# An opening of row products on TensorE: column tiles of 32, the shift carried through the taps as rows, one load queue, another stage order

**Profiler page.** The page is one execution under the profiler, slowest core; times in us unless marked ns, Lnnn a source line. Parts: engine busy times, 40 slices in busy tenths (PEclk is TensorE's granted clock), DMA queues, the critical chain, the costliest instruction groups (busy, mean ns, idle before and its releaser), DMA issues.

```text
span 509.3 us, 11073 instructions
## 1 busy us (share of the span) xinstructions
PE 457.3 (90%) x4116; PEld 289.5 (57%) x4148; DVE 355.2 (70%) x673; ACT 302.4 (59%) x974; POOL 268.7 (53%) x315
## 2 busy tenths in 40 slices
PE   3899999989999898899999999999998988775686
PEld 0586555645767755584767576656765744442332
DVE  4295868967997999679948696599789558425120
ACT  2272566856896976577776685768676647411100
POOL 4002254531353888387638754675668538447431
PEclk9768999988999999999999999999999999898779
DMA  8898134852276575643945664556447366641361
GB/s 324 278 308 324 37 89 100 234 126 42 42 138 133 124 156 127 135 106 63 186 88 143 123 107 104 125 104 138 105 84 139 70 125 107 109 118 44 59 104 41
DMA packets 144857, 65.03 MB, mean 128 GB/s; under 512 B 134690, under 2 KB 134946, under 8 KB 144420
## 3 DMA queue, kind: packets, MB, share of 16 engines
q1 hardware_dynamic: 143940, 61.16, 53.0%
q10 hardware_dynamic: 864, 3.16, 1.7%
HBM read 26.56 MB, written 4.19 MB: 60 GB/s over the span
## 4 chain that ended last, share of the span: by engine, by line
PE 56%; DVE 12%; POOL 9%; DMA 9%; issue 7%; ACT 3%; SPq 3%; POOLq 0%; ACTq 0%; DVEq 0%
PE F L942 13%; PE C L1034 13%; PE C L942 10%; PE S L1075 3%; PE W L1092 3%; PE F L971 3%; DMA xb<-in_x_dram 3%; DVE p L857 2%; DMA gT<-g 2%; PE W L942 2%; DVE qk L837 2%; POOL xb L583 2%; POOL prob L545 2%; PE S L1069 1%; POOL xb L540 1%
## 5 line engine op out<-in xcount | busy, mean ns | idle before, releaser
L1034 PE MATMUL C<-hT,cw 128*128 128x256 f16 x864 | 111.5, 280 | 0.4 <-DVE qk L837 0.4
L545 POOL TENSOR_TENSOR prob<-prob,rinv 128x1024 f32<-128x1024 f32 x32 | 61.8, 1931 | 70.4 <-DVE rinv L862 70.3
L1034 PEld LDWEIGHTS C<-hT,cw 128*128 128x128 f16 x864 | 83.7, 100 | 21.5 <-issue 4.4
L942 PE MATMUL F<-btw,gT 128*128 128x512 f16 x384 | 87.8, 386 | 7.5 <-DMA gT<-g 7.5
L667 ACT ACTIVATE prob<-S,nms 128x128 f32<-128x128 f32 x256 | 90.1, 378 | 6.5 <-DVE p L857 5.5
L638 ACT ACTIVATE qk<-C,bqk 128x256 f16<-128x256 f32 x128 | 52.6, 481 | 28.4 <-PE C L942 27.9
L942 PEld LDWEIGHTS F<-btw,gT 128*128 128x128 f16 x384 | 37.6, 100 | 53.6 <-DMA gT<-g 9.7
L837 DVE SCALAR_TENSOR_TENSOR qk<-C,bqk,qk 128x256 f16<-128x256 f32 x128 | 54.2, 472 | 8.4 <-ACT qk L638 8.2
L857 DVE SCALAR_TENSOR_TENSOR p<-prob,p 128x1024 f16<-128x1024 f32 x32 | 50.5, 1579 | 7.8 <-ACT p L676 7.6
L667 ACT ACTIVATION_READ_ACCUMULATOR prob<-S,nms 128x1 f32 x256 | 55.6, 217 | 0.0
L942 PE MATMUL F<-bsw,h 128*128 128x512 f16 x192 | 48.3, 405 | 8.0 <-DVE ob L936 7.8
(11 more groups left out here) (172 smaller groups left out, 757.0 us busy)
## 6 DMA issues: line engine op xcount, KB each, us to landing
xa<-in_x_dram SPq DMA_DIRECT2D x8, 512.0 KB, 4.3
xb<-in_x_dram SPq DMA_DIRECT2D x8, 512.0 KB, 5.0
out_dram<-xb SPq DMA_DIRECT2D x16, 256.0 KB, 2.2
wmb<-in_wmod_dram SPq DMA_DIRECT2D x1, 3072.0 KB, 18.2
raw<-in_cw_dram SPq DMA_DIRECT2D x3, 768.0 KB, 5.0
wma<-in_wmod_dram SPq DMA_DIRECT2D x4, 512.0 KB, 7.0
bt_raw<-in_btw_dram SPq DMA_DIRECT2D x2, 1024.0 KB, 8.2
cw_raw<-in_cw_dram ACTq DMA_DIRECT2D x2, 768.0 KB, 7.0
```

The source lines that it names most:

```text
L545: nc.gpsimd.tensor_tensor(prob[:], prob[:], rinv[:, i % 2].unsqueeze(2).broadcast_to([P, 8, P]), ALU.mult).then_inc(p_normal, 1)
L942: ins = nc.tensor.matmul(dst, stat(a), mov(b), start=first and i == 0, stop=last and i == 2)
L1034: ins = nc.tensor.matmul(bank_c[:, 0:CH], cw[:, i, a, c, tap, :], hT[:, j % 2, b, c, OWN - 1 + tap:OWN - 1 + tap + CH], start=step == 0, s ...
```

**Old kernel.**

| | us |
|---|---|
| median of 3 runs | 508.31 (507.48 to 512.79) |
| the profiled execution | 511.09, span 509.3 |

**Reference program.**

```python
mod = (_silu(L0_c) @ L0_wmod).reshape(L0_c.shape[0], 6, 1, -1)
sa, ca, ga, sb, cb, gb = (mod[:, i] for i in range(6))
ga = (2 * (ga >= 0) - 1) * jnp.maximum(jnp.abs(ga), 0.25)      # gb likewise
h = _layernorm(x, axis=-1) * (1 + ca) + sa
x = x + ga * attention(h)          # conv (3 taps) + conv_b, q k v, softmax in blocks of 128, wo, proj
h = _layernorm(x, axis=-1) * (1 + cb) + sb
x = x + gb * ffn(h)                # base_w, base_b, and the top 2 of 16 experts of rank 64
```

**Change tried.** The opening's products with few output rows are laid into column tiles of 32: the operand on the stationary side, the silu columns or the shift columns, is repeated to 32 columns (silw, shift), and products against different wide operands write different quarters of the partitions of one bank. Row 0 gives its two rows so, row 3 the three that were rows 3, 4 and 5, and fbias its four partial sums, which the later pick adds up. The shift goes through the taps the other way round: the raw conv weights are now the moving operand (384 columns a time), the result comes out as rows (vb:0:0), and a small selecting product turns the rows into columns (vb:0:1). The second chunk of x is loaded after wmod instead of before it, and the loads of the ScalarE queue move to SyncE's queue behind the transposes of chunks 0 and 1. SCHEDULE is another order of all stages, to the end of the kernel.

```diff
--- before.py
+++ after.py
@@ SCHEDULE
-        na:0:0 sil:0:0 nb:0:0 na:1:0 hs:0:0 row:0:0 halo:0:0 nb:1:0 cols:0:0 hs:1:0 sp:0:0 sp:0:1 vb:0:0 vb:0:1
-        c:0:3 sp:0:2 c:0:9 sp:0:5 c:0:9 sp:0:4 halo:1:0 c:0:9 sp:0:3 c:0:9 na:2:0 c:0:9 vb:0:2 c:0:9 sp:0:6 c:0:9
-        qk:0:1 c:0:6 qk:0:0 row:0:2 qk:0:5 qk:0:4 c:0:33 nb:2:0 c:0:3 pick:0:1 pick:0:0 qk:0:3 v:0:0 hs:2:0 s:0:0
-        m:0:0 na:3:0 qk:0:6 v:0:2 bias:0:0 row:0:3 c:1:6 e:0:0 c:1:6 s:0:1 nz:0:0 halo:2:0 c:1:3 pj:0:0 m:0:1 ph:0:0
-        c:1:6 qk:0:2 c:1:3 qk:0:7 c:1:12 e:0:1 row:0:4 c:1:3 pj:0:1 c:1:6 nz:0:1 c:1:3 nb:3:0 cols:0:1 qk:1:1 c:1:3
...
+        na:0:0 sil:0:0 halo:0:0 nb:0:0 hs:0:0 na:1:0 row:0:0 cols:0:0 nb:1:0 hs:1:0 sp:0:0 halo:1:0 sp:0:2 vb:0:0
+        c:0:15 sp:0:1 c:0:9 vb:0:1 sp:0:3 c:0:15 sp:0:4 c:0:15 sp:0:5 c:0:6 qk:0:2 c:0:12 qk:0:0 na:2:0 qk:0:5
+        sp:0:6 qk:0:1 row:0:2 c:0:15 nb:2:0 c:0:3 qk:0:4 c:0:15 pick:0:1 c:0:3 pick:0:0 hs:2:0 na:3:0 qk:0:7 qk:0:6
+        s:0:0 m:0:0 c:1:3 pj:0:0 c:1:3 e:0:0 row:0:3 c:1:3 halo:2:0 c:1:3 nz:0:0 c:1:9 qk:0:3 v:0:1 c:1:15 s:0:1
+        m:0:1 cols:0:1 ph:0:0 qk:1:1 qk:1:0 c:1:24 nb:3:0 c:1:3 e:0:1 pick:0:2 nz:0:1 c:1:3 pj:0:1 v:0:0 c:1:6 s:0:2
...
@@ -139,7 +138,8 @@
             k += 1
     CHI_USE = uses({"qk": 2, "v": 1})
     N_MOD = len(M_USE)
-    N_CONST, N_PICK = 9, 3
+    QUAD = 32
+    N_CONST, N_SEL = 9, 3
     C_COND = 3 + 3 * NC + 1
@@ -333,8 +337,8 @@
         SPLITS += [ffn_split(bsw, raw_bs, 1, (ld["raw"], 64), 0, 2), ffn_split(bsw, raw_bs, 1, (ld["raw"], 80), 2, 2),
                    ffn_split(arw, raw_ar, 1, (ld["raw"], 96))]
 
-        M_BANK = {("row", 0, 0): S[0][0], ("cols", 0, 0): W[0], ("vb", 0, 0): W[1], ("vb", 0, 1): F,
-                  ("vb", 0, 2): S[0][0], ("pick", 0, 0): S[0][1], ("pick", 0, 1): S[0][0], ("bias", 0, 0): W[0]}
+        M_BANK = {("row", 0, 0): S[0][0], ("cols", 0, 0): W[0], ("vb", 0, 1): W[1], ("pick", 0, 0): S[0][0],
+                  ("pick", 0, 1): S[0][1], ("bias", 0, 0): W[0]}
         w_bank = lambda stage: W[W_USE[stage] % len(W)]
         m_bank = lambda stage: M_BANK.get(stage, F)
 
@@ -379,10 +383,10 @@
                 sp.dma_start(xb[:, j % 2], xin[j + 2]).then_inc(ld_xb[j % 2], 16)
 
             wmod_v = wmod_in.rearrange("(k p) (m d) -> p k m d", p=P, m=6)
-            for i in range(2):
-                sp.dma_start(xa[:, i], xin[i]).then_inc(ld_xa[i], 16)
+            sp.dma_start(xa[:, 0], xin[0]).then_inc(ld_xa[0], 16)
             for c in range(DC):
                 sp.dma_start(wma[:, c, 0:2, :], wmod_v[:, c, 0:2, :]).then_inc(ld[f"wma{c}"], 16)
+            sp.dma_start(xa[:, 1], xin[1]).then_inc(ld_xa[1], 16)
             sp.dma_start(cw_raw[:, 0], cw_in[:, 0]).then_inc(ld["cw0"], 16)
             reload = []
             for stage in ORDER:
@@ -400,7 +404,12 @@
                         sp.dma_start_transpose(
                             hT[:, j % 2, :, :, OWN + b * P:OWN + (b + 1) * P].rearrange("p m c q -> p (m c) q"),
                             h16[:, b].rearrange("p m d -> p (m d)")).then_inc(h_moved[b], 16)
+                    if j == 0:
+                        for i in range(1, 3):
+                            sp.dma_start(cw_raw[:, i], cw_in[:, i]).then_inc(ld[f"cw{i}"], 16)
                     if j == 1:
+                        for i in range(3):
+                            sp.dma_start(pw_raw[:, i], pw_in[:, i]).then_inc(ld[f"pw{i}"], 16)
                         for i in range(2):
                             sp.dma_start(xa[:, i], xin[i + 2]).then_inc(ld_xa[i], 16)
                         sp.dma_start(wma[:, :, 2, :], wmod_v[:, :, 2, :]).then_inc(ld["ga"], 16)
@@ -411,7 +420,7 @@
                         for i in range(2):
                             sp.dma_start(xb[:, i], xin[i]).then_inc(ld_xb[i], 16)
                         sp.dma_start(wmb[:], wmod_v[:, :, 3:6, :]).then_inc(ld["wmb"], 16)
-                        sp.dma_start(bb_row[:], bb_in.rearrange("(a d) -> a d", a=1).broadcast_to([NB, D])
+                        sp.dma_start(bb_row[:], bb_in.rearrange("(a d) -> a d", a=1).broadcast_to([QUAD, D])
                                      ).then_inc(ld["bb"], 16)
                         sp.dma_start(ar_raw[:], ar_in).then_inc(ld["ar"], 16)
                     elif 2 <= j < NCH - 2:
@@ -450,8 +459,8 @@
                         sp.wait_ge(f_full, 2 * (j - 1) + n + 1)
                     sp.dma_start_transpose(gT[:, n].rearrange("p m c q -> p (m c) q"),
                                            g16[:].rearrange("p m k -> p (m k)")).then_inc(gt_moved[n], 16)
-                elif s == "row" and n == 5:
-                    sp.wait_ge(m_full, mod_by(("row", 3), ("row", 4), ("row", 5)))
+                elif s == "row" and n == 3:
+                    sp.wait_ge(m_full, M_USE["row", 0, 3] + 1)
                     sp.wait_ge(split_lo, split_by(6))
                     sp.dma_start(bs_raw[:], bsw_in).then_inc(ld["bs"], 16)
                     for g in range(2):
@@ -604,12 +614,6 @@
                         if j > 0:
                             act.wait_ge(h_moved[b], 16 * j)
                         nc.scalar.activation(h16[:, b, HI], xa[:, j % 2, b], ACT.Copy).then_inc(h_hi, 1)
-                    if j == 0:
-
-                        for n in range(1, 3):
-                            act.dma_start(cw_raw[:, n], cw_in[:, n]).then_inc(ld[f"cw{n}"], 16)
-                        for n in range(3):
-                            act.dma_start(pw_raw[:, n], pw_in[:, n]).then_inc(ld[f"pw{n}"], 16)
                 elif s == "c" and n[1] == STEPS - 1:
                     k, idx = bank(C_USE["c", j, n[0]])
                     act.wait_ge(c_full[k], idx + 1)
...
@@ -724,8 +728,15 @@
                 chain.inc(instruction)
                 dve.wait_ge(dve_chain, chain.k)
 
-            def clamp(g):
-                a, b = tmprow[:, 0], tmprow[:, 1]
+
+            wide = lambda t: t[:].rearrange("p k (i b) -> p k i b", b=NB)
+
+            def repeated(columns):
+                pairs = columns.rearrange("p (k b) -> p k b", k=DC)
+                return pairs.unsqueeze(2).broadcast_to([P, DC, QUAD // NB, NB])
+
+            def clamp(rows, at, to):
+                g, a, b = rows[at:to, :], tmprow[at:to, 0], tmprow[at:to, 1]
                 link(nc.vector.scalar_tensor_tensor(out=a, in0=g, scalar=-1.0, in1=g, op0=ALU.mult, op1=ALU.max))
                 link(nc.vector.tensor_scalar(b, g, 0.0, 2.0, ALU.is_ge, ALU.mult))
                 link(nc.vector.tensor_scalar(a, a, 0.25, None, ALU.max))
@@ -737,7 +748,8 @@
                     dve.wait_ge(sil_exp, 1)
                     link(nc.vector.tensor_scalar(silT[:, 2], silT[:, 1], 1.0, None, ALU.add))
                     link(nc.vector.reciprocal(silT[:, 1], silT[:, 2]))
-                    nc.vector.tensor_tensor(silT[:, 0], small[:, C_COND:], silT[:, 1], ALU.mult).then_inc(sil_done, 1)
+                    nc.vector.tensor_tensor(wide(silw), repeated(small[:, C_COND:]), repeated(silT[:, 1]), ALU.mult
+                                            ).then_inc(sil_done, 1)
                     nc.vector.tensor_scalar(bqk[:], small[:, 3:3 + 2 * NC], QK_SCALE, None, ALU.mult).then_inc(sil_done, 1)
                     bv = small[:, 3 + 2 * NC:3 + 3 * NC]
                     link(nc.vector.tensor_scalar(bv16[:, HI], bv, V_SCALE, None, ALU.mult))
@@ -762,40 +774,47 @@
                         nc.vector.tensor_tensor(h16[:, b, LO], xa[:, j, b], h16[:, b, HI], ALU.subtract).then_inc(h_lo, 1)
                 elif s == "row":
                     dve.wait_ge(m_full, M_USE[stage] + 1)
-                    dst = (ga_row if n == 2 else gb_row)[:] if n % 3 == 2 else row_ab[:, n % 3]
+                    dst = {0: row_ab, 2: ga_row, 3: row_cdg}[n]
+                    copied = nc.vector.tensor_copy(dst[:], m_bank(stage)[0:dst.shape[0], :])
                     if n == 0:
-                        nc.vector.tensor_copy(row_ab[:, 1], S[0][1][0:NB, :])
-                    copied = nc.vector.tensor_copy(dst, m_bank(stage)[0:NB, :])
-                    if n % 3 == 2:
+                        copied.then_inc(m_done, 1)
+                    else:
                         link(copied)
-                        clamp(dst).then_inc(m_done, 1)
-                    else:
-                        copied.then_inc(m_done, 1)
+                        clamp(dst, 0 if n == 2 else 2 * QUAD, dst.shape[0]).then_inc(m_done, 1)
                 elif s == "cols":
                     dve.wait_ge(m_full, M_USE[stage] + 1)
-                    at = lambda m: m_bank(stage)[:, m * DC * NB:(m + 1) * DC * NB].rearrange("p (k b) -> p k b", k=DC)
+                    at = m_bank(stage)[:, 0:2 * DC * NB].rearrange("p (k m b) -> p m k b", k=DC, m=2)
                     scale = CW_SCALE if n == 0 else FFN_SCALE
-                    nc.vector.tensor_copy(modT[:, 2 * n], at(0))
-                    nc.vector.tensor_scalar(modT[:, 2 * n + 1], at(1), 1.0, scale, ALU.add, ALU.mult).then_inc(m_done, 1)
```

(133 more changed lines are left out.)

63 lines of the change are left out of this document (23 added, 40 removed).

**Estimate beforehand.** TensorE was taken to bound the kernel early: about 8 us from the opening and 9.9 from later rows, together 18 us, less 3 given back, makes 493 us, range 484 to 503.

**Effect.** Faster: a run takes 3.8% less time than it did.

The changed kernel takes 491.04 us, median of 6 runs (490.08 to 493.11), against 509.87 us for the kernel before (6 runs); the ratio is 0.9622, 95% interval 0.9581 to 0.9663. The profiled executions are 511.09 and 490.08 us.

The account below looks back on a forecast made before the run.

Parts of the forecast that it names:

- Column tiles overlap in float32: Later rows: wmb rows three abreast, 10.8 to 3.6 us, FFN bias row four abreast, 3.6 to 0.9; another 9.9 us.
- The sign that the forecast went by: Attention product on half arrays: 72 instructions of 221 ns mean charged only 2.6 us, taken to bear out overlapping column tiles.
- the case without overlap: If float32 tiles do not overlap, the row savings vanish and some 501 us remain.
- Row 0, the first two modulation rows, ends near 13 us: Opening's row product, 7.66 to 17.35 us: two products side by side, loads not awaiting second input chunk; 4 us sooner.
- The shift goes through the convolution taps in 3 to 5 us as rows: Opening's taps, 5.25, 5.12 and 2.58 us before: as twelve products of 384 columns, three abreast, 3 to 5 us.
- The transposes of h land 6 us sooner, which lets the weights be split: Opening: ScalarE waits until 22.70 us for transposes before splitting weights; with fewer loads beside them, some 6 us sooner.
- The convolution starts near 24 us, gain 8 us in the opening: Convolution start moves from 30.09 to near 24 us; with the third tap group gone, gain about 8 us.
- TensorE time removed early moves the end almost whole: First 110 us: TensorE bounds the kernel, so its time removed there should move the end almost whole; 18 us together.
- The busy row that the forecast went by: TensorE's busy row reads 9 or 10 tenths after the opening, up to about 400 us; taken as TensorE bounding the kernel.
- 3 us given back for waits, clock and the different order: Subtracted from the 18 us gain: 3 us for waits on splits, lower granted clock after idle gaps, and different order.
- The way to a slower end: New order makes TensorE wait for VectorE and transposes, 2.5 us in eight chunks: costs 20 us, near 514; slower 0.06.

**Why the prediction was right, and where its reasons were not.**

The forecast was 493 us (484 to 503); 491.04 us was measured. The main cause is that the opening's row products take less of TensorE, together with a stage order that lets the saved time through: TensorE is busy 26.9 us less, some 22 us of it in these products, and the kernel is 18.8 us faster by the medians, 3.78% by the ratio. Neither half does it: with the short products and new loads in the old order the kernel was 2.14% faster, and the new order in the old kernel made it 1.44% slower. By the run with the order and the products of the change but the loads of before, still 3.43% faster (2.56 to 4.29), the loads are the smaller part.

- **Column tiles overlap in float32.** Right. The modulation rows made from wmb, 24 instructions of about 0.6 us, went from 10.8 to 3.6 us as forecast, the FFN bias row from 3.6 to 1.1 (0.9 forecast). Issued one tile after the other, the wmb rows took 7.1 us and the kernel 495.59 us. The Trainium skill, page "TensorEngine Tiling (Array Packing)", section "Key Properties", says that different tiles can execute weight loads and matmuls in parallel; the trace agrees, with three tiles side by side in a third of the time, here with two f32 instructions to each product. The sign that the forecast went by was weak: it set the mean duration of the attention products on half arrays (72 of 221 ns) against the 2.6 us that they keep TensorE busy. Instructions overlap without tiles too: in the kernel before, the convolution's 864 of 280 ns mean, on the whole array, keep it busy 111.5 us, not 242. By the forecast's own terms the case without overlap would have ended near 503 us (493 and the 9.9 of the rows), not 501.
- **Row 0, the first two modulation rows, ends near 13 us.** It ended at 12.3 (7.23 plus 5.07 us) instead of 17.35. But its last microseconds were worth nothing: made 2.7 us longer, with the taps lengthened too, it left the start of the taps where it was (20.71 against 20.87 us), because they wait for the conv weights.
- **The shift goes through the convolution taps in 3 to 5 us as rows.** It took 4.22 us, at a granted clock of 0.64. Not all of that saving is due to the tiles: the 13.0 us of before held two groups of 5.25 and 5.12 us at a granted clock of 0.50. At the 2.58 us of the third group, which ran at 1.00, the two would have taken 5 us less, an estimate.
- **The transposes of h land 6 us sooner, which lets the weights be split.** Right: ScalarE writes the next h at 15.85 us, without waiting for them, instead of 22.70. With the loads put back as they were, it waits until 22.35 us again and the convolution starts at 28.24. What that is worth at the end was not settled (ratio 0.9657, 0.9571 to 0.9744).
- **The convolution starts near 24 us, gain 8 us in the opening.** 25.02 us; the missing microsecond is the wait for the last conv weights at 20.87 us, which the forecast had not seen as the next limit. At the product that spreads the first gate (ga) over the partitions the lead was 9.0 us.
- **TensorE time removed early moves the end almost whole.** This step failed as it was put: it took TensorE for the only limit and left out what the other engines do in their order. It came true with the new order only. With the short products and the new opening, but the old order from chunk 1 on, the convolution started at 26.08 us and the kernel still took 500.78 us. Its trace shows two places. Between 60 and 130 us TensorE idled 10.3 us (3.0 in the kernel before), waiting for VectorE and for the edges of transposed blocks, up to 4.06 us at a time. At 194 us it waited 4.55 us for a transposed block of the FFN (3.34 before), and the 24 products behind the wait took 8.19 us at a granted clock of 0.65 instead of 5.35 at 1.00. So half of what this kernel loses against the whole change is idle time (5.1 us), and half is the same TensorE work made longer (5.4 us) at a lower granted clock. The busy row that the forecast went by, 8 and 9 tenths in the slices up to 400 us, hides how little slack VectorE's queue has behind TensorE: 56.7 of 70 us busy there before, and its work in a fixed order. Where the time went is read from the traces; which stages of the new order bring it back was not tried apart.
- **3 us given back for waits, clock and the different order.** This term had the wrong sign for the order. Put back, the old order costs 1.64% of the time (8 us), or 2.1% with the opening left new. The forecast came out near 491 us because products and bias row were sized well and, by luck, because the order repaid about what the old one would have lost; had only products and loads been changed, it would have been some 6 to 8 us too low.
- **The way to a slower end**, that the new order makes TensorE wait in every later chunk, did not happen with the short products. Nor did it with the long ones, though the new order alone took 518.51 us: TensorE is idle 7.5 us more there than in the kernel before (spans of 516.6 and 509.3 us, busy 457.1 and 457.3), and 5.9 of them lie in the first 40 us, where it waits 6.0 us at once for the transposes of h before the first convolution.

**What to carry to other kernels.**

When a few-row product is laid into column tiles, count the time of one tile's share and not the sum (here 3.6 us for 10.8), and issue the tiles in turn, not one after the other (7.1 us). Where every engine walks one fixed list, time taken from the busiest engine shows at the end only if the next engine's work in that list can move up too: read, just behind the saving, how busy that engine is and what it does ahead of the one result that is waited for. Judge a new list together with the change it came with; each tried alone misleads. When a wait appears, read also the granted clock of the products behind it: here that cost more (2.8 us) than the wait's own growth (1.2 us).

**What the runs showed of the hardware.**

Products sorted by tile still overlapped: 7.1 us for the wmb rows, between 3.6 (in turn) and 10.8 (before, in three separate stages). The tap products took 7.9 us sorted by tile and 4.2 in turn, at granted clocks of 0.67 and 0.64. Why part of the overlap stays was not tried.

The granted clock decided half of what two of the three old tap groups cost. One group of 24 took 5.25 us at a granted clock of 0.50, the 1.2 GHz level, in the kernel before, after 2.46 us in which TensorE was busy 0.63 us; with the new order alone the same group took 2.87 us at 0.96, after 2.59 us with 0.71 busy. What TensorE did just ahead was nearly the same, so these rows do not show what lowered the clock in the one and not in the other. In the changed kernel the taps ran at 0.64, after 8.57 us with 1.03 busy.
